# Two-layer gated cross-attention with a mixture of experts: both contexts stay in SBUF, and their transposes are issued between the turns of single tiles

**Profiler page.** One profiled execution on the slowest core, in us unless ns is written; L12 is line 12 of the kernel. 1 busy time (PEld: TensorE's weight loads), 2 busy tenths in 40 slices (PEclk: granted clock), 3 DMA queues, 4 the chain that ended last, 5 costly groups with the idle time before them and its releaser, 6 DMA issues.

```text
span 294.5 us, 7120 instructions; the slowest of 8 cores (289.1 to 294.5 us)
## 1 busy us (share of the span) xinstructions
PE 251.6 (85%) x2838; PEld 196.6 (67%) x2838; DVE 218.9 (74%) x423; ACT 185.2 (63%) x329; POOL 124.7 (42%) x153
## 2 busy tenths in 40 slices
PE   7594879999997309997998979999798898899994
PEld 7473458777876206774866757768566577899893
DVE  3677899878898405698977764696889995549994
ACT  1547577877875323776676855766566778347683
POOL 5414440000459060266787432673599070014443
PEclk9788699999999958999999989999999999999999
DMA  7999798989999998679999999789999999400000
GB/s 166 311 310 176 122 211 136 175 165 152 180 213 135 174 174 156 121 113 255 126 248 227 210 210 202 153 160 217 195 233 218 163 199 181 68 2 2 3 3 14
DMA packets 139898, 47.70 MB, mean 162 GB/s; under 512 B 134942, under 2 KB 135514, under 8 KB 139738
## 3 DMA queue, kind: packets, MB, share of 16 engines
q1 hardware_dynamic: 135594, 38.96, 74.7%
q10 hardware_dynamic: 4272, 8.30, 12.9%
HBM read 13.56 MB, written 0.10 MB: 46 GB/s over the span
## 4 chain that ended last, share of the span: by engine, by line
PE 38%; DVE 22%; issue 14%; DMA 13%; ACT 7%; POOL 3%; SPq 1%; ACTq 0%; POOLq 0%; DVEq 0%
DMA pt_first<-Plo 10%; DVE Plo L1051 8%; PE banks L639 5%; PE banks L617 5%; PE banks L641 4%; PE banks L640 4%; PE banks L619 4%; PE banks L618 4%; PE banks L543 3%; DMA first_raw<-in_ctx_main 3%; PE banks L574 3%; PE banks L583 2%; DVE mx L1076 2%; DVE first_raw L1118 2%; POOL xrstd L445 1%
## 5 line engine op out<-in xcount | busy, mean ns | idle before, releaser
L826 ACT ACTIVATE Phi<-prob,rinv 128x1444 f16<-128x1444 f32 (+3 forms) x40 | 61.2, 1529 | 26.2 <-DVE rinv L1064 15.5
L842 ACT ACTIVATE prob<-banks,negm 128x772 f32<-128x772 f32 (+3 forms) x54 | 63.2, 1172 | 20.6 <-DVE negm L1078 12.8
L1051 DVE SCALAR_TENSOR_TENSOR Plo<-prob,rinv,Phi 128x1444 f16<-128x1444 f32 (+3 forms) x40 | 74.5, 1862 | 1.5 <-DMA pt_first<-Plo 1.4
L1078 DVE TENSOR_REDUCE negm<-banks 128x1 f32<-128x1444 f32 (+1 forms) x26 | 43.1, 1658 | 34.7 <-PE banks L619 34.6
L639 PE MATMUL banks<-pt_first,Xhi 128*128 128x128 f16 (+3 forms) x334 | 57.3, 218 | 6.5 <-DMA pt_first<-Plo 6.4
L617 PE MATMUL banks<-XThi,QThi 128*128 128x512 f16 (+4 forms) x134 | 48.7, 363 | 14.3 <-issue 12.2
L640 PE MATMUL banks<-pt_first,Xhi 128*128 128x128 f16 (+3 forms) x334 | 57.0, 217 | 0.0
L641 PE MATMUL banks<-pt_first,Xlo 128*128 128x128 f16 (+3 forms) x334 | 56.9, 217 | 0.0
L619 PE MATMUL banks<-XThi,QTlo 128*128 128x512 f16 (+4 forms) x134 | 48.1, 359 | 0.0
L618 PE MATMUL banks<-XTlo,QThi 128*128 128x512 f16 (+4 forms) x134 | 48.1, 359 | 0.0
L639 PEld LDWEIGHTS banks<-pt_first,Xhi 128*128 128x128 f16 (+1 forms) x334 | 32.5, 99 | 11.6 <-issue 5.8
(11 more groups left out here) (154 smaller groups left out, 545.7 us busy)
## 6 DMA issues: line engine op xcount, KB each, us to landing
wraw<-in_experts ACTq DMA_DIRECT2D x24, 256.0 KB, 4.1
wraw<-in_folds SPq DMA_DIRECT2D x1, 2048.0 KB, 14.1
first_raw<-in_ctx_main ACTq DMA_DIRECT2D x2, 704.0 KB
wraw<-in_folds SPq DMA_DIRECT2D x2, 512.0 KB, 9.3
rest_params<-in_rest_params SPq DMA_DIRECT2D x1, 708.0 KB, 16.4
space<-in_ctx_main SPq DMA_DIRECT2D x1, 704.0 KB
first_raw<-in_ctx_main ACTq DMA_DIRECT2D x2, 256.0 KB, 6.1
pt_first<-Phi SPq DMA_TRANSPOSE x27, 4.3
```

Source lines behind the costliest of these rows:

```text
L826: fn(Phi[:r, h, 0:keys], prob[:r, h, 0:keys], ACT.Copy, scale=rinv[:r, h:h + 1]).then_inc(S["hi_ready"], 1)
L842: fn(prob[:r, h, key:key + width], flat[:r, base:base + width], ACT.Exp, bias=negm[:r, h:h + 1], accum_out=lsum[:r, h, part:part + 1]).the ...
L1051: v.scalar_tensor_tensor(out=Plo[:r, h, cols], in0=prob[:r, h, cols], scalar=rinv[:r, h:h + 1], in1=Phi[:r, h, cols], op0=ALU.mult, op1=AL ...
L1078: v.reduce_max(negm[:r, h:h + 1], scores, AX.X, negate=True).then_inc(S["negm_ready"], 1)
```

**Timings so far.**

| | before |
|---|---|
| time, median of 3 runs | 296.31 us (294.76 to 297.89) |
| time of the profiled execution | 296.25 us |
| its span, by the profile (slowest core, core 3) | 294.5 us (cores: 289.1 to 294.5) |
| granted clock of TensorE, mean of the span (core 3) | 0.953 |
| TensorE (PE) busy | 251.6 us, 85% |
| VectorE (DVE) busy | 218.9 us, 74% |
| ScalarE (ACT) busy | 185.2 us, 63% |
| GpSimd (POOL) busy | 124.7 us, 42% |

**Reference program.**

```python
# x: (16, 100, 128) tokens; ctx_1024: (16, 1444, 128) context, used by BOTH attention layers
x = x + tanh(g_xattn[0]) * L0_xattn(ctx_1024, layernorm(x))    # 8 heads of 64; keys = 1444 + 100
x = x + tanh(g_ffn[0])   * L0_ffn(layernorm(x))
x = x + tanh(g_xattn[1]) * L1_xattn(layernorm(x), ctx_1024)    # 16 heads of 64; keys = 1444
x = x + tanh(g_ffn[1])   * L1_ffn(layernorm(x))                # 8 experts, top 2

# L0_xattn(context, latents)
xn = layernorm(context) * ln_m_w + ln_m_b          # layer 0: the NORMALISED context
kv = concatenate([xn, ln], axis=-2) @ Wkv
out = softmax(q @ k.T * scale) @ v @ Wout
# L1_xattn(x, context)
k, v = context @ Wk.T, context @ Wv.T              # layer 1: the context AS IT IS
out = softmax(q @ k.T * scale) @ v @ Wo.T + bo
```

**Change tried.** Each context is loaded once. The buffer that ScalarE or VectorE (batch 0) and GpSimd (batch 1) write the normalised rows to is now another one (`norm`) than the one that the raw rows lie in (`raw`); `again` and its two pairs of loads are gone, and `x_split` reads `raw[b]`. `x_split` makes all of `Xhi` first, announced by `x_hi`, and then `Xlo` in two halves, announced by `x_lo`. The four turns of `turn_rows` are issued at other places of SyncE's queue: for job 2 between the two turns of tile 9 and ahead of those of tile 10 (they stood ahead of those of tiles 11 and 12), for job 3 in the middle of tiles 17 and 19 (they stood ahead of tiles 20 and 21). The normalisation and the statistics of batch 1 and some weight folds of the first ten steps are spread over other steps.

```diff
-last(1, ("fold", 3))
-first(2, ("W", 0))
-for _k in range(3):
-    first(3 + _k, ("X", 1, _k))
-last(3, ("W", 1))
-last(5, ("fold", 4))
-first(6, ("Q", 1, 0))
-last(6, ("fold", 5))
-first(7, ("fold", 6))
+first(2, ("fold", 3))
+first(3, ("X", 1, 0))
+last(3, ("W", 0))
+first(4, ("X", 1, 1))
+last(4, ("W", 1))
+first(5, ("Q", 1, 0))
+first(6, ("X", 1, 2))
+last(6, ("fold", 4))
+first(7, ("fold", 5))
 first(8, ("Q", 1, 1))
-first(9, ("fold", 7))
+first(9, ("fold", 6))
+last(9, ("fold", 7))
...
-for _k in range(len(CHUNKS)):
-    POOL_WORK[_k] += [("ctx_norm", _k)]
-for _j, _v in ((2, (10, 11)), (3, (17, 18))):
-    for _k in range(2):
-        POOL_WORK[_v[_k]].append(("x_split", _j, _k))
+for _k, _g in enumerate((1, 3, 5)):
+    POOL_WORK[_g] += [("ctx_norm", _k)]
+for _j, _g in ((2, 10), (3, 17)):
+    POOL_WORK[_g] += [("x_split", _j, 0), ("x_split", _j, 1)]
+    POOL_WORK[_g + 1] += [("x_split", _j, 2)]
...
-SP_WORK[6] += [("turn_back", 1, 0)]
+SP_MID[6] += [("turn_back", 1, 0)]
 SP_WORK[7] += [("turn_back", 1, 1)]
-for _j, _g in ((2, 11), (3, 20)):
-    for _k in range(2):
-        SP_WORK[_g + _k] += [("turn_rows", _j, _k)]
+SP_MID[9] += [("turn_rows", 2, 0)]
+SP_WORK[10] += [("turn_rows", 2, 1)]
+SP_MID[17] += [("turn_rows", 3, 0)]
+SP_MID[19] += [("turn_rows", 3, 1)]
 ACT_WORK = [[] for _ in range(NT)]
-ACT_WORK[2] += [("again", 0)]
-ACT_WORK[12] += [("again", 1)]
...
-        raw = [w[:, 0:KT * C].rearrange("p (t c) -> p t c", c=C) for w in (first_raw, space)]
+        CW = KT * C
+        raw, norm = ([w.rearrange("p (t c) -> p t c", c=C) for w in pair] for pair in (
+            (first_raw[:, 0:CW], space[:, E * 3 * FF - CW:E * 3 * FF]), (space[:, CW:2 * CW], space[:, 0:CW])))
...
             def turn_rows(j, part):
 
                 b = JOBS[j].batch
+                sp.wait_ge(S[("x_hi", "x_lo")[part]], j - 1)
                 if part == 0:
-                    sp.wait_ge(S["x_rows"], j - 1)
                     sp.wait_ge(S["score_ready"], PART[JOBS[b].first + JOBS[b].T])
...
-                for rows, cols, ready, name in ((Phi, PThi, "hi_ready", "pt_hi"), (Plo, PTlo, "lo_ready", "pt_lo")):
+                for part, (rows, cols, ready, name) in enumerate(((Phi, PThi, "hi_ready", "pt_hi"), (Plo, PTlo, "lo_ready", "pt_lo"))):
+                    for kind, *args in SP_MID[n] if part else []:
+                        turns[kind](*args)
                     sp.wait_ge(S[ready], n + 1)
...
             def x_split(j, k):
                 b = JOBS[j].batch
-                tiles = slice(k * KT // 2, (k + 1) * KT // 2)
-                pool.wait_ge(S[f"again_{b}"], 32)
-                pool.wait_ge(S["v_ready"], JOBS[b].first + JOBS[b].T)
-                plink(g_.tensor_copy(Xhi[:, b, tiles, :], raw[0][:, tiles, :]))
-                last = g_.tensor_tensor(Xlo[:, b, tiles, :], raw[0][:, tiles, :], Xhi[:, b, tiles, :], ALU.subtract)
-                if k:
-                    last.then_inc(S["x_rows"], 1)
+                if k == 0:
+                    pool.wait_ge(S["v_ready"], JOBS[b].first + JOBS[b].T)
+                    g_.tensor_copy(Xhi[:, b, 0:KT, :], raw[b]).then_inc(S["x_hi"], 1)
+                    pool.wait_ge(S["x_hi"], j - 1)
+                    return
+                tiles = slice((k - 1) * KT // 2, k * KT // 2)
+                last = g_.tensor_tensor(Xlo[:, b, tiles, :], raw[b][:, tiles, :], Xhi[:, b, tiles, :], ALU.subtract)
+                if k == 2:
+                    last.then_inc(S["x_lo"], 1)
...
-                if g < len(CHUNKS):
-                    link(ctx_stats(1, *CHUNKS[g]))
-                    ctx_variance(*CHUNKS[g])
+                if g < 5:
+                    lo, hi = ((0, 4), (4, 6), (6, 8), (8, 10), (10, KT))[g]
+                    last = ctx_stats(1, lo, hi)
+                    if g % 2 == 0:
+                        link(last)
+                        ctx_variance(*CHUNKS[g // 2])
...
             def chunk_norm(n):
                 dve.wait_ge(S["ctx_rstd"], n + 1)
                 for t in range(*CHUNKS[n]):
-                    last = v.tensor_scalar(raw[0][:, t, :], raw[0][:, t, :], mv[:, t, 0:1], rstd_k[:, t:t + 1],
+                    last = v.tensor_scalar(norm[0][:, t, :], raw[0][:, t, :], mv[:, t, 0:1], rstd_k[:, t:t + 1],
                                            ALU.subtract, ALU.mult)
```

More of the change, by code:

```diff
@@ L187 @@
 SP_WORK = [[] for _ in range(NT)]
+SP_MID = [[] for _ in range(NT)]
 SP_WORK[0] += [("turn_back", 0, 0), ("turn_back", 0, 1)]
-SP_WORK[6] += [("turn_back", 1, 0)]
+SP_MID[6] += [("turn_back", 1, 0)]
 SP_WORK[7] += [("turn_back", 1, 1)]
-for _j, _g in ((2, 11), (3, 20)):
-    for _k in range(2):
-        SP_WORK[_g + _k] += [("turn_rows", _j, _k)]
+SP_MID[9] += [("turn_rows", 2, 0)]
+SP_WORK[10] += [("turn_rows", 2, 1)]
+SP_MID[17] += [("turn_rows", 3, 0)]
+SP_MID[19] += [("turn_rows", 3, 1)]
 ACT_WORK = [[] for _ in range(NT)]
-ACT_WORK[2] += [("again", 0)]
-ACT_WORK[12] += [("again", 1)]
 for _n, _g in enumerate([g for g in range(12, NT) if g not in (17, 18)][:WPIECES]):
@@ L317, in flamingo_core @@
         gu_banks = [[banks[:, n, :] for n in pair] for pair in ((3, 4), (5, 0))]
-        S = {n: sem(n) for n in """x_in ctx_0 ctx_1 ctx_2 ctx_b1 again_0 again_1 norm_params_in rest_params_in
+        S = {n: sem(n) for n in """x_in ctx_0 ctx_1 ctx_2 ctx_b1 norm_params_in rest_params_in
             first_fold_in second_fold_in fold_in small_in wstage_0 wstage_1 wstage_2 wstage_3 out_in
@@ L322, in flamingo_core @@
             var_ready rstd_ready ctx_var ctx_rstd normed normed_first normed_b1 xq_ready piece_ready piece_hi piece_done
-            lat_shift_ready xt_turned xt_hi nmr_ready xt_ready lat_split rows_turned0 rows_turned1 x_rows xt_done0 xt_done1
+            lat_shift_ready xt_turned xt_hi nmr_ready xt_ready lat_split rows_turned0 rows_turned1 x_hi x_lo xt_done0 xt_done1
             score_ready max_ready negm_ready exp_done sum_ready hi_ready lo_ready pt_hi0 pt_hi1 pt_hi2 pt_lo0 pt_lo1 pt_lo2 rinv_ready v_ready zt_done
@@ L453, in ctx_norm @@
                 lo, hi = CHUNKS[k]
-                rows = raw[1][:, lo:hi, :]
+                rows = norm[1][:, lo:hi, :]
                 ctx_power(len(CHUNKS) + k, lo, hi)
                 pool.wait_ge(S["ctx_rstd"], len(CHUNKS) + k + 1)
-                plink(g_.tensor_tensor(rows, rows, mv[:, lo:hi, 0:1].to_broadcast([P, hi - lo, C]), ALU.subtract))
+                plink(g_.tensor_tensor(rows, raw[1][:, lo:hi, :], mv[:, lo:hi, 0:1].to_broadcast([P, hi - lo, C]), ALU.subtract))
                 g_.tensor_tensor(rows, rows, rstd_k[:, lo:hi].unsqueeze(2).to_broadcast([P, hi - lo, C]),
@@ L547, in turn_context @@
                 for s in range(GROUP):
-                    last = tr(out[:, s * P:(s + 1) * P], raw[b][:, k * GROUP + s, :], ident[:, :])
+                    last = tr(out[:, s * P:(s + 1) * P], norm[b][:, k * GROUP + s, :], ident[:, :])
                 return last
@@ L630, in values @@
                 elif t == 0:
-                    pe.wait_ge(S["x_rows"], job.index - 1)
+                    pe.wait_ge(S["x_lo"], job.index - 1)
                 for name in ("pt_hi", "pt_lo"):
@@ L798, in turned_values @@
                 last.then_inc(S["zt_done"], 1)
[L800 to L807, removed]
             def weights(n):
@@ L815, in weights @@
                 act.dma_start(wstage[:, n % 4, :], a["experts"][n // 3, n % 3]).then_inc(S[f"wstage_{n % 4}"], 16)
-            loads = {f.__name__: f for f in (again, weights)}
+            loads = {f.__name__: f for f in (weights,)}
             def prob_hi(n):
@@ L875, in _ @@
             for t in range(*CHUNKS[0]):
-                last = fn(raw[0][:, t, :], raw[0][:, t, :], ACT.Identity, scale=rstd_k[:, t:t + 1], bias=nmr_k[:, t:t + 1])
+                last = fn(norm[0][:, t, :], raw[0][:, t, :], ACT.Identity, scale=rstd_k[:, t:t + 1], bias=nmr_k[:, t:t + 1])
             last.then_inc(S["normed_first"], 1)
```

**After the run.** Run time went down by 3.8%.

The changed kernel took 284.58 us, the median of 4 runs (283.93 to 287.39), beside 296.31 us for the kernel before (three of its four runs; the fourth took 307.02 us). The ratio is 0.9622 (95% interval 0.952 to 0.9724), so about 11 us were gained. A second comparison gave 283.16 us beside 292.55 us, ratio 0.9686 (0.964 to 0.9731), about 9.4 us.

A forecast was written before the change was run, and what follows sets the result against it. TensorE was taken to bound the kernel through the attention, except for a 12.23 us stall at job 2's start. Sum: 296.3 - 12.2 (stall) - 1.3 (clock) + 2 (waits for Plo) = about 285.0 us, range 280.5 to 290.0 us.

The forecast's parts named there:

- TensorE bounds the attention except for this stall: Attention, 56 to 96 us: TensorE busy 38.42 of 40 us, VectorE 33.80; TensorE stands still 12.23 us at job 2's start.
- The cause is SyncE's queue: Start of job 2: Xlo's turn issued only at 106.22 us behind blocked turns; earlier issue removes nearly all of 12.23 us.
- 1.3 us more from the granted clock behind the stall: First matmuls of job 2, 0.4 us apart at a clock of 0.74: perhaps 1.3 us more gained.
- About 2 us come back as longer waits for `Plo`: Tiles 9 to 11: the two turns press on the probabilities; waits for Plo may grow 1 to 2 us, summed as 2.
- Early spreading and the missing first load, a microsecond at most: Early respreading of work and the missing first context reload: together they shift about a microsecond at most.
- the sum: Whole kernel: 296.3 - 12.2 - 1.3 + 2 = about 285 us.
- All cores land near 283 us of span: All cores: stalls are smaller where spans are shorter, so all land near 283 us; time is 1.7 us above span.
- two cores: Cores the span forecast cited: core 0, stall 6.6 us of 289.7 us span; core 5, 8.8 of 292.0.
- The feared slower case: SyncE's in-order queue: a mid-tile turn waits while ready probabilities stand behind it; 299 us; slower by over 1%: 0.03.

The follow-up runs named there:

- the repeat: The changed kernel itself, word for word, run again beside the kernel before: 283.16 us (6 runs), ratio 0.9686 (0.964 to 0.9731).

**Why the prediction was right, and where it was not.**

**What caused the gain.** TensorE stood still at the start of layer 1's first job (job 2, tile 14), for 6.3 to 12.5 us on the eight cores (median 8.9), because the turned context (its columns) had not landed. In the changed kernel it doesn't wait there at all, and the step from tile 13 to tile 14 fell from 14.2 to 5.4 us (median of the cores), 8.8 of the 10.5 us that the median core's span lost. Two causes acted together on one queue:

- The second load of a context, 722 KB on ScalarE's queue at about 90 us, slowed the transposing DMAs of SyncE's queue. With the load the longest issue in that stretch took 6.8 us (median of the cores; 8.87 on the core with the longest span), without it 3.2 us. With the loads alone taken out of the old kernel the wait fell to 2.8 to 5.3 us and the time to 287.33 us beside 292.55 us: 5.2 us of the 9.4 us that the whole change gains in that comparison.
- The turn of `Xlo`, the low halves of the context, stood behind the two probability turns of tile 11. With the loads gone but job 2's turns at their old places, the changed kernel's TensorE waited 2.9 to 4.0 us and the ratio was 0.9836, where the whole change has 0.9686 on the same chip: about 4 us.

In the kernel before, the wait on each core was 0.5 to 3.0 us shorter than the issues of those two probability turns together: 14.71 us of issues and 12.23 us of waiting on the slowest core, 8.95 and 6.62 us on another. This also tells why the stall differs so much from core to core: on the two cores with over 12 us both issues were long (8.87 and 5.84 us, 7.11 and 7.26 us), on the others only one took over 5 us.

The causes overlap. With one turn of the old kernel moved ahead of tile 11 and the loads left in, the ratio was already 0.9878 (0.9828 to 0.9928), which the interval of the loads alone (0.9774 to 0.9871) overlaps, so the times give no firm ranking. The step from tile 13 to tile 14 shows that both cures are needed: 14.2 us before, 7.4 us with the loads alone gone, 9.2 us in the changed kernel with the loads put back (TensorE then stands waiting for `Plo`, the low halves of the probabilities), and 5.4 us with both.

**Point by point.**

- "TensorE bounds the attention except for this stall": right. In the 14 us between 96 and 110 us it is now busy for 12.5 to 14.0 us on every core, and its busy time over the kernel moved by 0.5 us.
- "The cause is SyncE's queue; both turns will be issued near 81 and 85 us and land before they are due, and nearly all of the 12.23 us will go": right. They were issued at 78.50 and 83.55 us, and the 12.2 us went on that core. The prediction named the load and the place together and did not divide the stall between them; the runs show that both had to go. But 12.23 us was one core in one execution; the median core had 8.9 us.
- "1.3 us more from the granted clock behind the stall": the direction is shown on that core. The clock of that stretch is 1.00 instead of 0.74, and the first matmuls start 0.23 us apart instead of 0.38. The size was not isolated; on other cores the clock stayed below full speed there (0.88 on core 5).
- "About 2 us come back as longer waits for `Plo`": the cost came, but the sum lacked what pays for it. Between tiles 8 and 14 TensorE waited 1.55 us for `Plo` in the changed kernel (0.85 in the repeat), and not at all in the four kernels in which job 2's turns stand ahead of tile 11 or later. With only those turns put back late, the waits over the whole kernel fell from 7.5 to 5.95 us. But taking the loads out, which the sum did not credit with this, shortened the same waits by more: from 8.1 to 5.15 us in the old kernel with nothing else changed. On balance they fell from 8.1 to 7.5 us, so the net 2 us of the sum is wrong. With the loads put back into the changed kernel they were 10.75 us, 2.65 us over the kernel before.
- "Early spreading and the missing first load, a microsecond at most": not settled for the first, too low for the second. With the first ten steps as before the ratio was 0.979 (0.9716 to 0.9864), which overlaps the change's 0.9686 (0.964 to 0.9731); in the traces the last tile starts 0.1 to 1.6 us later. TensorE's wait of 3.10 us for VectorE near 28 us is gone, but one of 2.67 us for ScalarE's exponentials stands in its place. The median core reached tile 13 1.1 us sooner in the changed kernel, but 1.4 us sooner with the loads alone gone, so this is no sign of the spreading.
- "All cores land near 283 us of span": the slowest did (282.6 us), the others didn't. They ended 4.8 us apart (277.8 to 282.6 us), where it was 5.4 us before. The prediction reasoned from two cores whose shorter spans went with shorter stalls. Cores 2 and 7 don't fit: 292.8 us with a stall of 12.5, and 289.1 with 9.0, which leaves 280.3 and 280.1.
- The feared slower case, a turn that blocks ready probabilities behind it in the queue, came only as the 0.85 to 1.55 us of waits for `Plo`. Between 75 and 95 us no issue on core 3 took over 3.33 us; the longest on any core was 5.85 us.

That the forecast of 285.0 us came so near the measured 284.58 was in part luck. The sum took one core's stall, 3.3 us above the median core's, and a cost of 2 us that on balance did not come. And it left out 1.1 us gained ahead of tile 13 and 0.8 us behind tile 27 (median of the cores). Core 3 itself, whose stall the sum used, lost 14.9 us of span and not 11.5.

**What stays open.** The new places of job 3's turns and the new order of the split were not run apart. From tile 14 to tile 27 the changed kernel takes 70.2 us (median of the cores), the old one with the loads gone 68.5 us. In all five executions with job 3's turns early, TensorE waits 2.0 to 2.6 us for `Plo` between tiles 20 and 23 and not at all between 23 and 27. In the three with the old places the wait is 1.55 to 2.25 us between 23 and 27, and there is none between 20 and 23 (all medians of the cores). So those turns mainly move the wait; what makes the rest of the 1.7 us is open. Nor was the 256 KB expert piece, issued right behind the second load, taken away alone.

**Issue and landing.** The load delayed the turns in two ways. Their issues grew, and where an issue stayed short the turn landed late: with one turn moved and the load left in, the turn of `Xlo` was issued in 2.72 us on core 2 and landed 11.4 us after its start, where it took 4.1 us on core 3 with the loads alone gone. The Trainium skill, "DMA: Bandwidth & Descriptors", section "Issuing engines are not separate DMA queues", says that DMAs of the scalar and sync engines "will ultimately run on the same 16 DMA engines and interleave with each other". The traces agree: a load issued on ScalarE's queue delayed the landing of a turn issued on SyncE's. The Trainium skill, "Perfetto Trace Analysis", section "DMA Instruction — HWDGE (DVE, Sync)", says that the reported time of such an instruction is that of waiting for and using the descriptor generator and of pushing its semaphores, and not the data's movement. That fits an issue whose length depends on other traffic (2.70 us without the load, 8.87 us with it, on core 3, for one turn of the same size); which part of the issue grew, no run here shows.

**What to carry to other kernels.**

When an engine stalls with no releaser named, look at the queue that feeds it for issues that take several times their usual length, and at which load on another queue started just before them. A load that is off the critical path by its own data can still delay a transposing DMA that is on it. Take such a load away (keep the data in SBUF if it was there before), and move the needed transfer ahead of whatever is written in front of it: either one left 3 to 4 us of waiting at the median core here, and only both left less than 2. When a load goes, credit every transfer beside it and not only the one that stalls: here the waits for the probabilities lost 3 us too. Read the stall on every core before pricing it: the slowest core had 12.2 us, the median core 8.9.

**What the runs showed of the hardware.**

- Issues of transposing DMAs on SyncE's queue, eight traces, 30 to 240 us: of the 1867 with no plain load issued on ScalarE's queue in the 6 us before or during them, none took over 3.45 us (median 1.5). All 64 that took over 4.4 us began within 6 us after such a load.
- Behind the 722 KB load and the 256 KB piece that follows it the longest issue was 9.38 us; in the kernels without the second load, where 256 KB pieces are all that comes, it was 5.85 us.
- A load issued on ScalarE's queue also delays the landing. Where the 722 KB load was issued 0.2 to 0.9 us before the turn of `Xlo`, this landed 9.6 to 17.9 us after its issue began (one trace, eight cores); where the load was issued over 4 us behind it, over 9 us ahead of it or not at all, 3.9 to 6.1 us (seven traces). Behind a 256 KB piece issued 0.9 to 1.9 us ahead of it, it took 4.0 to 5.4 us.
- Which issue is hit differs from core to core. In the kernel with one turn moved, the long issue was the critical turn on core 1 (9.38 us; the load was issued 0.87 us before it) and the one behind it on core 2 (6.07 us; the load was issued 0.35 us before the critical turn). Their waits for the columns were 11.2 and 3.9 us.
- The same program showed the same stall at 6.3 us on one core and 12.5 us on another in one execution.
